# Turning the first chunk's probabilities with a DMA transpose, with the values four units behind the scores

### What does this kernel compute?

```python
xn = _layernorm(x, axis=-1)
q = (xn @ Wq).reshape(b, s, 32, 128)
kv = xn @ Wkv
k, v = (kv[..., :128], kv[..., 128:])
scores = jnp.einsum('bqhd,bkd->bhqk', q, k) * scale
scores = jnp.where(causal, scores + slopes * (key_pos - query_pos), -jnp.inf)
attn = softmax(scores)
out = jnp.einsum('bhqk,bkd->bqhd', attn, v).reshape(b, s, h) @ Wo
z = jnp.einsum('bsd,nd->bsn', xn, A_w)          # gate: softmax of the 16 highest of 64 router scores
ffn = jnp.einsum('bsn,on->bso', z * gate, B_w) * 2
return x + out + ffn
```

### Which lines change?

In the first chunk (c == 0) TensorE's transposes and ScalarE's copies are left out, and the sync queue issues one DMA transpose per unit, from the ring of probabilities to the ring of turned probabilities in SBUF, after the unit's exponentials (`a_e`) and after the values of four units before (`p_av`). It counts them in four semaphores `t_p`, one for each slot of the ring. The values wait for `t_p`, and ScalarE's exponentials wait for it before they write a slot again. The values of the first chunk come four units behind the scores instead of three. The counters of the parts that TensorE turns and ScalarE copies begin at the second chunk (`P1`). The second chunk is worked as before.

```diff
-LAG = [3, 3]
+LAG = [4, 3]
+    t_p = sems("t_p", 4)
+    P1 = PART[(1, 0)]
...
             for s in range(UN + LAG[c]):
+                if c == 0 and s < UN:
+                    E.wait_ge(a_e, s + 1)
+                    if s >= 4:
+                        E.wait_ge(p_av, s - 3)
+                    L = (s % NT + 1) * 128
+                    E.dma_start_transpose(out=pt_ring(0, s)[:, 0:L // 128, :],
+                                          in_=p_ring(0, s)[:, 0:L]).then_inc(t_p[s % 4], 16)
                 u = s - LAG[c]
...
-            E.wait_ge(a_t, PART[(c, u + 1)])
+            if c == 0:
+                E.wait_ge(t_p[u % 4], 16 * (u // 4 + 1))
+            else:
+                E.wait_ge(a_t, PART[(c, u + 1)] - P1)
...
-                if s >= LT:
+                if c and s >= LT:
                     transposes(c, s - LT)
...
-                        if f == 0 and t == 0 and i in (4, 10) and i // 6 < LT:
+                        if f == 0 and t == 0 and i in (4, 10) and c and i // 6 < LT:
                             transposes(c, UN - LT + i // 6)
...
-                if 0 <= u < UN:
+                if c and 0 <= u < UN:
                     for i, (ka, kz) in enumerate(unit_parts(c, u % NT)):
-                        part = PART[(c, u)] + i
+                        part = PART[(c, u)] - P1 + i
...
-                if s >= RING[c]:
-                    E.wait_ge(p_t, PART[(c, s - RING[c] + 1)])
+                if c == 0 and s >= RING[c]:
+                    E.wait_ge(t_p[s % 4], 16 * (s // 4))
+                if c and s >= RING[c]:
+                    E.wait_ge(p_t, PART[(c, s - RING[c] + 1)] - P1)
```

### What does the profiler show before the change?

The page is one execution under the profiler, slowest core; times in us unless marked ns, Lnnn a source line. Parts: engine busy times, 40 slices in busy tenths (PEclk is TensorE's granted clock), DMA queues, the critical chain, the costliest instruction groups (busy, mean ns, idle before and its releaser), DMA issues.

```text
span 3183.0 us, 56101 instructions; the slowest of 8 cores (3174.0 to 3183.0 us)
## 1 busy us (share of the span) xinstructions
PE 2862.4 (90%) x19744; PEld 1553.6 (49%) x19744; DVE 1591.7 (50%) x2262; ACT 1442.2 (45%) x2049; POOL 120.8 (4%) x227
## 2 busy tenths in 40 slices
PE   0789999999979999993799999999999997999999
PEld 0445555455544444441456565655666564444444
DVE  1435655656541000012459999998989995000000
ACT  1326666666640000001348888888888885000000
POOL 0000000000010010000000000000000001010000
PEclk9999999999989999997899999999999999999999
DMA  9843323233367577648812212121221217567752
GB/s 201 197 80 65 63 55 66 54 65 61 57 116 179 126 144 153 141 100 202 190 37 44 42 35 49 36 49 36 39 45 36 50 23 146 126 130 149 157 126 73
DMA packets 234317, 298.00 MB, mean 94 GB/s; under 512 B 163248, under 2 KB 171440, under 8 KB 222640
## 3 DMA queue, kind: packets, MB, share of 16 engines
q0 software_dynamic: 39568, 155.37, 28.4%
q1 hardware_dynamic: 176048, 105.48, 14.0%
q10 hardware_dynamic: 18432, 33.56, 2.8%
HBM read 379.46 MB, written 34.08 MB: 130 GB/s over the span
## 4 chain that ended last, share of the span: by engine, by line
PE 76%; issue 8%; ACT 7%; DVE 5%; DMA 4%; SPq 1%; ACTq 0%; DVEq 0%; POOL 0%; POOLq 0%
PE PS L368 31%; PE PS L287 22%; PE PS L264 7%; PE PS L275 6%; PE PS L337 5%; ACT PP L553 4%; PE PS L315 2%; PE PS L307 2%; DMA xnT<-wqsb 2%; DMA xnT<-QC 1%; DVE stats L389 1%; DVE cols L459 1%; DVE S L452 1%; ACT QC L524 1%; ACT wqsb L494 1%
## 5 line engine op out<-in xcount | busy, mean ns | idle before, releaser
L287 PE MATMUL PS<-xnT,wqsb 128*128 128x512 bf16 x4096 | 1005.3, 379 | 31.9 <-ACT QC L524 29.4
L368 PE MATMUL PS<-xnT,QC 128*128 128x512 bf16 x4096 | 910.3, 379 | 18.3 <-DMA QC<-cst 10.0
L452 DVE SCALAR_TENSOR_TENSOR S<-basesb,PS 128x1024 f32<-128x1024 f32 (+7 forms) x768 | 676.6, 905 | 311.0 <-PE PS L337 309.4
L459 DVE TENSOR_REDUCE cols<-S 128x1 f32<-128x128 f32 (+15 forms) x512 | 658.5, 1286 | 32.7 <-issue 3.4
L561 ACT ACTIVATE PP<-S,cols 128x128 bf16<-128x128 f32 (+15 forms) x512 | 619.3, 1210 | 86.3 <-DVE cols L459 83.4
L368 PEld LDWEIGHTS PS<-xnT,QC 128*128 128x128 bf16 x4096 | 399.4, 98 | 502.6 <-issue 25.6
L287 PEld LDWEIGHTS PS<-xnT,wqsb 128*128 128x128 bf16 x4096 | 374.4, 98 | 416.9 <-issue 63.0
L553 ACT COPY PP<-PS 128x1024 bf16<-128x1024 bf16 (+7 forms) x768 | 557.6, 764 | 0.5
L472 DVE TENSOR_TENSOR S<-PS,S 128x512 f32<-128x512 f32 x128 | 88.3, 691 | 903.1 <-PE PS L368 872.4
L264 PE MATMUL PS<-V,PP 128*128 128x129 bf16 x4352 | 330.7, 220 | 98.3 <-ACT PP L553 97.1
L264 PEld LDWEIGHTS PS<-V,PP 128*128 128x128 bf16 x4352 | 271.9, 98 | 227.0 <-issue 183.4
(11 more groups left out here) (45 smaller groups left out, 555.1 us busy)
## 6 DMA issues: line engine op xcount, KB each, us to landing
xnT<-wo POOLq DMA_DIRECT2D x144, 512.0 KB, 23.0
wqsb<-wq POOLq DMA_DIRECT2D x64, 1024.0 KB, 8.2
S<-x SPq DMA_DIRECT2D x128, 256.0 KB, 5.6
out<-S ACTq DMA_DIRECT2D x128, 256.0 KB, 5.3
PP<-x SPq DMA_DIRECT2D x8, 2048.0 KB, 10.2
S<-x SPq DMA_DIRECT2D x8, 2048.0 KB, 10.4
QC<-awt POOLq DMA_DIRECT2D x8, 1024.0 KB, 34.3
QC<-wkv POOLq DMA_DIRECT2D x4, 1024.0 KB, 22.5
```

Source lines behind the costliest of these rows:

```text
L287: mm = E.matmul(bank(6).rearrange("p (t n) -> p t n", t=4), wqs[:, h % 2, k, :], xnT[:, tt * 4:(tt + 1) * 4, k, :], start=(k == 0), stop=( ...
L368: mm = E.matmul(bank(g % 4), lhs, wo_r[:, gi % WOS, i % 4, :], start=(i == 0), stop=(i == KO - 1))
L452: E.scalar_tensor_tensor(s_ring(c, s)[:, ka:kz], base[:, S - q0 + ka:S - q0 + kz], SLOPES[h], slot(part % 2)[:, 0:kz - ka], ALU.mult, ALU. ...
L459: E.tensor_reduce(c_nm[s % 4], s_ring(c, s)[:, 0:parts[-1][1]], axis=AX.X, op=ALU.max, negate=True).then_inc(v_m, 1)
```

### What were the times without the change?

| what | value |
|---|---|
| time, median of 3 runs | 3302.94 us (3218.33 to 3351.45) |
| profiled execution, its own time | 3184.6 us |
| span in the trace, slowest core | 3183.0 us |
| TensorE, busy share of the span | 90% |
| VectorE, ScalarE, GpSimd | 50%, 45%, 4% |
| granted TensorE clock, mean of the eight cores | 0.981 to 0.983 |
| 235 to 920 us (attention of the first chunk): PE, DVE, ACT busy | 624.57, 407.38, 440.26 us of 685 |
| the same stretch: DMA share | 0.33 |
| DMA transposes of 128 x 4096 (xnT), issue to landing, median | 6.7 us |

### What was expected?

TensorE was taken to set the pace in the first chunk's attention. Gains of 120 us against losses of 93 and 20 us came to about nothing; against the median of 3302.94 us it forecast 3275 us, range 3150 to 3390 us.

### What happened to the run time?

The kernel now needs 2.3% more time.

The changed kernel took 3284.88 us (median of 4 runs, 3282.33 to 3664.94), beside 3260.64 us for the kernel before in the runs then at hand. The ratio is 1.0232 with a 95% interval of 1.0165 to 1.0299: slower by 2.3%, though the interval leaves open whether by more than 2%. A few runs of every kernel here were lengthened by a lower clock on half of the chip; the ratios leave them out, and every profile shown is of an undisturbed run. The profiled execution has a span of 3283.4 us, against 3183.0 us before.

A forecast was written before the change was run, and what follows sets the result against it.

The forecast's parts named there:

- the wait for ScalarE's copies goes: First chunk's attention, before the values: of TensorE's 59.8 us wait for ScalarE's copies, 45 us are gained by four units of lag.
- transposes leave TensorE: First chunk's attention: removing 104.1 us of transposes from TensorE gains about 75 us, as their ends overlap the next matmuls.
- late transposes, once per head: First chunk, while the next query weights load: values come 2 to 4 us late, 31 x 3 = 93 us lost.
- end of the attention: End of the first chunk: output weights flood the queues, the last dozen units wait for slow turns, 20 us lost.
- the strongest way to slower: First chunk: each stall drops TensorE's clock, 2 to 3 us more lost per head, giving 3380 us; slower had chance 0.32.
- the queue and the latency would not limit the quiet stretches: First chunk between loads: a four-block turn issues in 1.175 us and lands in 2.4 us, against 2.7 us per unit.

### Why was the prediction wrong: the stall's price without the clock?

The main cause, in a sentence: once per head the 1024 KB load of query weights holds up a DMA transpose (9.8 us to landing instead of 2.8), TensorE waits about 4 us for it 29 times, and then computes for a few us at a lower clock; cutting these loads took the changed kernel from 3284.88 to 3133.61 us, from a ratio to the kernel before of 1.0232 to one of 0.9771. On the slowest core the bursts cost 165.4 us of the stretch from the first score to the last query matmul, more than the 96.8 us that the change gains there.

The prediction was a sum of four terms that came to about nothing (-7 us), with 3275 us as the forecast and slower than 2% given 0.32. That 3275 lies near the measured 3284.88 us is luck: it was counted from the median of 3302.94 us, while the profiled run of the kernel before took 3184.6; and from that median the sum gives 3296 us, so 21 us of the forecast have no term. From the first score to the first output matmul the changed kernel needs 810.3 us where the one before needed 710.3, and the same terms measured are:

| term | forecast, us | measured, us | from |
|---|---|---|---|
| the wait for ScalarE's copies goes | -45 | -53.3 | lag of four alone: 681.3 to 628.0 |
| transposes leave TensorE | -75 | -43.5 | that kernel, 628.0, against DMA transposes with the loads cut, 584.5 |
| late transposes, once per head | +93 | +165.4 | 749.9 with the loads, 584.5 without |
| end of the attention | +20 | +31.4 | 29.0 to 60.4 |
| sum | about 0 | +100.0 | |

These are the slowest core of each profile, and they do not start alike: from 200 to 235 us the granted clock was 1.00 on every core before, and 0.81 on the slowest cores of the three kernels beside it. On the cores that were granted 1.00 there in all four kernels the same terms are, in the mean, -60, -43, +152 and +32 us, together +81 us. No term changes its sign or its place by this.

- The mechanism that was forecast, a transpose that lands late because the next weights load, was right, and so was its size at the source: 2 to 4 us late, 31 times. Measured: 113.2 us of waits in 29 of about 3.9 us.
- The step that failed is the price of that stall, +93 us in the sum and +165.4 measured. The sum took the idle time alone, 31 x 3 us, and left the clock to a rival, the strongest way to slower, which named 2 to 3 us more per head; with these the term is 155 to 186 us, which holds the measured one. After a wait of 4.45 us the next eight query matmuls took 3.57 us instead of 1.89; that is the lower of TensorE's two levels, 1.2 GHz instead of 2.4. Of the 165.4 us, 113.2 are waits. The other 52 are mostly slower work: the query matmuls were 500.8 us busy (1929 of them), against 466.9 us (1953) where the loads were cut, which alone is 34 us. The clock by stretch on the changed kernel, 4 us each:

```profile
622.00:626.00 4.00, 2.76 (x18) 1.15 (x15) 1.56 (x4) 1.34 (x4) 0.00 (x0) 1.00 1.00 186
626.00:630.00 4.00, 0.73 (x8) 0.53 (x9) 0.00 (x1) 0.00 (x0) 0.00 (x0) 0.96 1.31 150
630.00:634.00 4.00, 3.91 (x17) 1.65 (x15) 1.16 (x3) 1.04 (x3) 0.00 (x0) 0.61 0.09 17
```

  TensorE worked 0.73 of the 4 us from 626 us on, and in the next 4 us it was granted 0.61. The Trainium skill, in "TensorE: Matmul & The Clock Gate", Part 1: The HAM clock gate, says that TensorE is throttled to half its clock by default and that activity releases it; the trace agrees, in that 3.57 us is close to twice 1.89. Before the change, 53.1 us of waits up to 901 us came in 60 pieces of at most 1.0 us, and the clock stayed at 1.00.
- A second term was mis-sized: the transposes were credited with too much. They were 104.1 us busy, from which 75 us was kept. Turning by DMA, undisturbed, took only 43.5 us off the kernel that has the same lag and still transposes on TensorE. Matmuls overlap: in the trace before, seven transposes start at 883.06 us and the next group at 883.45 us, 0.056 us for each block, while the mean duration of one is 0.220 (lines of the kernel before):

```profile
883.06 0.55 PE L275 MATMUL PS<-identsb,PP 128*128 128x128 bf16 x7
883.45 1.89 PE L287 MATMUL PS<-xnT,wqsb 128*128 128x512 bf16 x8
```

  By this estimate 1152 blocks are 65 us. The rest of the difference was not tested; a new wait of 10.7 us of the query matmuls for ScalarE is part of it.
- The lag needed no DMA. One line of the change, the lag of four, gave 53.3 of the 96.8 us of gain, and alone it made the kernel faster, at a ratio of 0.9817. The prediction counted it as a part, 45 us, but not as a change that could stand apart.
- The end was foreseen in kind, 31.4 us instead of 20: behind 16 loads of output weights a transpose took up to 44.0 us, and with these loads cut the part shrank to 19.3 us. The two stalls there are 21.99 and 19.51 us:

```profile
1003.84 0.92 PE L276 MATMUL PS<-V,PP 128*128 128x129 bf16 x7 [21.99 <-DMA PP<-PP]
1004.55 0.63 PE L349 MATMUL PS<-kT,QC 128*128 128x512 bf16 x1
1024.70 1.02 PE L276 MATMUL PS<-V,PP 128*128 128x129 bf16 x8 [19.51 <-DMA PP<-PP]
```

- That the queue and the latency would not limit the quiet stretches was right: with the query weight loads cut to 32 KB TensorE waited 0.7 us for 238 transposes, which landed in 2.6 us in the median and 5.6 at most. The Trainium skill, in "DMA: Bandwidth & Descriptors", Anatomy of one DMA, gives a fixed part of about 2.0 us for a DMA of GpSimd's path; the trace agrees, in that those 32 KB loads, of GpSimd's queue, landed in 2.1 us in the median. The shortest transposes, from the sync queue, landed in 2.2 us.
- Why a transpose waits for nearly the whole load is shown in part. With the load cut into eight pieces, one per unit, the waits fell from 113.2 to 16.4 us though the DMA engines were busier (1.01 instead of 0.63), so the amount is not the cause. The packets of the changed kernel, by queue, from the issue of the late transpose at 619.3 us to 625 us and then to 627 us, when the load lands (q0 is the load, q1 the transposes; packets, MB, share of 16 engines):

```profile
q0 software_dynamic: 106, 0.87, 89.5%
q1 hardware_dynamic: 25, 0.01, 0.8%
...
q1 hardware_dynamic: 893, 0.22, 70.5%
q0 software_dynamic: 31, 0.12, 30.2%
```

  While the load runs, 25 packets of transposes get through, and 893 as it ends. A packet of the load has some 8 KB and one of a transpose some 250 bytes. The Trainium skill, in "DMA: Bandwidth & Descriptors", Queues, rings and completion order, says that each DMA engine takes turns between the queues packet by packet; the trace does not contradict it, as a turn for each of the load's 128 packets of 8 KB would bring the transpose of 7 blocks (229 KB, some 900 packets) only 128 of its own before the load is through. Whether the size of the packets is what holds the transpose up, and why it got only 25, no run here tested.

### What carries over to other kernels?

A DMA in the middle of a tight chain is worth its latency in the worst burst beside it, not its median: look for the largest load that shares the DMA engines and ask whether the lag covers a transfer that lands when that load does (here 9.8 us against 2.8), or cut the load into pieces (113.2 us of waits became 16.4). A wait of TensorE can cost more than its length, when the matmuls behind it run at a lower clock: here 29 waits of about 4 us cost some 52 us on top of their 113.2, while the waits of at most 1.0 us before the change left the clock at 1.00. And where a change has two parts, price each alone: here the one-line lag was a gain of 1.8%, and the DMA made a loss out of it.

### What was not expected of the hardware?

The load's delay is nearly all or nothing. In the head shown, a transpose issued 1.2 us before a 1024 KB load landed in 2.8 us, and one issued 1.3 us after it in 9.8 us, 2.2 us after the load itself. Over 29 heads of that core, the last transpose before the load (1.0 to 2.1 us earlier) landed in 2.7 to 3.4 us, and the first one behind it (1.2 to 1.7 us later) in 8.0 to 12.1 us, always 0.7 to 3.1 us after the load. Eight smaller loads of the same bytes raised the DMA engines' busy share from 0.63 to 1.01, and still the slowest transpose landed sooner, in 8.0 us instead of 12.1.
